# A drain of TensorE behind the products as the signal of fetched q and of sums, in the attention of a graph network

### What does this kernel compute?

```python
def gt_layer(x, ntype, etype, src, dst, Wk, Wq, Wv, Wa, Watt, Wmsg, pri, skip, g, b):
    n = x.shape[0]                                     # 6250 nodes, 128 wide, 8 heads of 16
    k = typed_linear(x, ntype, Wk).reshape(n, H, HS)
    q = typed_linear(x, ntype, Wq).reshape(n, H, HS)
    v = typed_linear(x, ntype, Wv).reshape(n, H, HS)
    kT = jnp.einsum('nhd,htdo->nhto', k, Watt)         # for each of 32 relations
    vT = jnp.einsum('nhd,htdo->nhto', v, Wmsg)
    kw = kT[src, :, etype]                             # 100000 edges, sorted by dst
    m = vT[src, :, etype]
    a = jnp.einsum('ehd,ehd->eh', kw, q[dst]) * pri[:, etype].T / SQRT_D
    att = edge_softmax(a, dst, n)
    msg = (m * att[:, :, None]).reshape(-1, H * HS)
    hag = jax.ops.segment_sum(msg, dst, num_segments=n)
    h = jax.nn.silu(typed_linear(hag, ntype, Wa))
    alpha = jax.nn.sigmoid(skip[ntype])[:, None]
    h = h * alpha + x * (1.0 - alpha)
    ...
    return (h - mu) * jax.lax.rsqrt(var + 1e-05) * g + b
# two such layers, then a dense layer, the residual and a layernorm
```

### What was edited?

In `fetch_q` and in `sum_quad` the last product of a group no longer carries the increment of the semaphore. A drain of TensorE is put behind the group, and the drain increments it. The counts are the same.

```diff
@@ fetch_q
                     for s in range(QUAD):
-                        ins = nc.tensor.matmul(bank[Q_BANK[at]][:, s * D:(s + 1) * D], onehotT[:, at, s],
+                        nc.tensor.matmul(bank[Q_BANK[at]][:, s * D:(s + 1) * D], onehotT[:, at, s],
                                                q_rows[:, bass.ds(tiles[s], 1), :].rearrange("p a n -> p (a n)"), start=True, stop=True)
-                    ins.then_inc(q_psum, 1)
+                    pe.drain().then_inc(q_psum, 1)
@@ sum_quad
                             ins = nc.tensor.matmul(into[:, s * SUMC:(s + 1) * SUMC], onehots[:, at, 2 * pair + s],
                                                    rows[:, block_.r, slot, RHS0:TABLE_ROW], start=True, stop=True)
-                        ins.then_inc(sum_psum, 1)
+                        pe.drain().then_inc(sum_psum, 1)
```

### Where does the old version spend its time?

One profiled execution on the slowest core, in us unless ns is written; L12 is line 12 of the kernel. 1 busy time (PEld: TensorE's weight loads), 2 busy tenths in 40 slices (PEclk: granted clock), 3 DMA queues, 4 the chain that ended last, 5 costly groups with the idle time before them and its releaser, 6 DMA issues.

```text
span 3745.8 us, 54391 instructions
## 1 busy us (share of the span) xinstructions
PE 2367.8 (63%) x11863; PEld 1727.2 (46%) x11954; DVE 2826.2 (75%) x7495; ACT 1698.2 (45%) x3970; POOL 2554.8 (68%) x2596
## 2 busy tenths in 40 slices
PE   2577777466666666666577767646666666666555
PEld 1233333455555555555333333345555555555443
DVE  7567666488878888887678878758888888887765
ACT  2567666133433343334366766613333334334445
POOL 4566664777777777774466656477777777777746
PEclk8889888577777777776699989967877777777666
DMA  8899997545555554445599999754454445444341
GB/s 160 347 409 410 416 415 316 165 140 137 142 144 140 139 142 137 133 133 144 126 409 370 398 403 401 315 153 133 134 137 133 132 137 138 133 133 132 96 142 42
DMA packets 338347, 783.59 MB, mean 209 GB/s; under 512 B 105387, under 2 KB 266315, under 8 KB 325519
## 3 DMA queue, kind: packets, MB, share of 16 engines
q0 software_dynamic: 110672, 651.37, 48.9%
q1 hardware_dynamic: 218899, 128.02, 13.4%
q10 hardware_dynamic: 8448, 0.53, 0.2%
HBM read 336.43 MB, written 573.52 MB: 243 GB/s over the span
## 4 chain that ended last, share of the span: by engine, by line
POOL 33%; DMA 22%; issue 17%; PE 12%; DVE 8%; ACT 4%; SPq 2%; DVEq 1%; POOLq 0%; ACTq 0%
POOL region L823 29%; DMA relation_table<-region,scatter_node 15%; DMA region<-relation_table,key_of 6%; PE bank L1316 3%; PE bank L1144 3%; ACT region L906 2%; PE bank L1299 2%; DVE sums L1793 2%; SPq L545 2%; PE bank L1174 1%; DVE region L1582 1%; POOL region_q L730 1%; DVEq L1782 1%; PE bank L1165 1%; DVE region_q L1764 1%
## 5 line engine op out<-in xcount | busy, mean ns | idle before, releaser
L823 POOL DMA_INDIRECT region<-relation_table,key_of x1664 | 1649.1, 991 | 517.5 <-issue 474.6
L1316 PE MATMUL bank<-region,arena 128*128 128x136 f32 x3328 | 791.3, 379 | 692.7 <-DVE sums L1793 587.2
L1316 PEld LDWEIGHTS bank<-region,arena 128*128 128x128 f32 x3328 | 625.3, 260 | 822.5 <-DVE sums L1793 738.4
L906 ACT COPY region<-bank 128x512 f32<-128x512 f32 x1152 | 622.9, 602 | 373.2 <-DMA relation_table<-region,scatter_node 225.8
L1582 DVE COPY region<-bank 128x512 f32<-128x512 f32 x896 | 584.4, 684 | 259.9 <-DMA relation_table<-region,scatter_node 175.3
L1299 PE MATMUL bank<-region_q 128*128 x3328 | 675.5, 369 | 149.0 <-DVE region_q L1764 78.2
L1144 PE MATMUL bank<-sums,arena 128*128 128x512 bf16 x1958 | 600.8, 415 | 264.0 <-ACT region L906 178.2
L1042 ACT ACTIVATE arena<-iota_free,minus_dst 128x128 f32<-128x128 f32 x1664 | 527.3, 387 | 373.5 <-PE bank L1316 369.7
L1299 PEld LDWEIGHTS bank<-region_q 128*128 128x128 f32 x3328 | 606.4, 272 | 188.9 <-issue 184.4
L1756 DVE TENSOR_TENSOR region<-bank,region 128x512 f32<-128x512 f32 x416 | 285.7, 687 | 373.7 <-DMA region<-relation_table,key_of 347.5
L1793 DVE TENSOR_TENSOR sums<-sums,bank 128x136 f32 x1664 | 470.9, 283 | 66.6 <-DVE sums L1793 34.4
(11 more groups left out here) (251 smaller groups left out, 2482.2 us busy)
## 6 DMA issues: line engine op xcount, KB each, us to landing
arena<-edge_places SPq DMA_DIRECT2D x416, 128.0 KB
region<-relation_table,key_of POOLq DMA_INDIRECT x1664, 3.0
arena<-run_breaks SPq DMA_DIRECT2D x416, 32.0 KB
region_q<-q_rows SPq DMA_DIRECT2D x6, 768.0 KB, 6.5
aggregated_rows<-one_less_alpha SPq DMA_DIRECT2D x17, 256.0 KB, 4.1
region<-aggregated_rows SPq DMA_DIRECT2D x16, 272.0 KB, 3.1
sums<-relation_weight_parts SPq DMA_DIRECT2D x32, 128.0 KB, 10.1
x_sorted<-arena SPq DMA_DIRECT2D x16, 256.0 KB, 12.1
```

The costliest lines, as they stand in the source:

```text
L823: pool.indirect_dma_start(out=rows[:, block_.r, q * QUAD + s], out_offset=None, in_=table, in_offset=bass.IndirectOffsetOnAxis(ap=key_of[: ...
L906: nc.scalar.copy(stage[:, r, :, k * HS:(k + 1) * HS], bank[TABLE_BANK + k % TABLE_BANKS][:, :].rearrange("p (t o) -> p t o", t=RT)).then_i ...
L1316: ins = nc.tensor.matmul(into[:, s * SUMC:(s + 1) * SUMC], onehots[:, at, 2 * pair + s], rows[:, block_.r, slot, RHS0:TABLE_ROW], start=Tr ...
```

### How long did it take before?

| | us |
|---|---|
| time, median of 3 (lowest, highest) | 3745.4 (3745.35, 3750.75) |
| the profiled execution's own time | 3747.59 |
| span of its profile | 3745.8 |
| TensorE busy with products (weight loads) | 2367.8 (1727.2) |
| VectorE busy | 2826.2 |
| ScalarE busy | 1698.2 |
| GpSimd busy | 2554.8 |
| mean granted clock of TensorE | 0.776 |

### What was expected?

GpSimd's gathers were taken to set the attention's pace, with most of TensorE's added drain time going into idle time. About 10 us after late gathers and a few in the tails were entered as 3745 + 9: 3754 us, range 3741 to 3785.

### Faster or slower?

Change in run time: +3.9%.

The changed kernel takes 3921.7 us (median of 10 runs, 3858.2 to 3931.1), the kernel before beside it 3747.2 us. The ratio is 1.0389, with a 95% interval of 1.0341 to 1.0437: clearly slower. The ratio is taken over the faster of the changed kernel's runs, which differ among themselves by 1.9%, so it stands for a loss of about 146 us where the two medians are 174 us apart.

The account below looks back on a forecast made before the run.

Parts of the forecast that it names:

- GpSimd set the pace before: In the attention, 1664 gathers at 1.30 us each, 5.2 us a quad, were said to set the pace.
- the change gives TensorE 0.6 to 1.1 us more a quad: Three drains a quad in the attention were said to add this to TensorE, 250 to 450 us in all.
- 4.6 us at the low clock: TensorE's time for a quad in the attention before the change, reckoned as about 2.07 + 2 x 1.27 us.
- a drain's own time: The cost of each drain itself on TensorE, estimated at 0.1 us without a profile row.
- The sum: The forecast total for the whole kernel: 3745 + 9, giving 3754 us.
- most of it goes into idle time: TensorE's added time in the attention was said to go mostly into its 692.7 + 149.0 us of idle time.
- a third more on GpSimd's 31.4 us: GpSimd's wait for TensorE after late gathers was said to grow by a third, 10 us reaching the end.
- 10 us and "a few" in the tails: 10 us from bursts after late gathers, plus a few us in two tails where VectorE waits for last sums.
- the 5.7% and 5.0% of the chain: TensorE's shares of the chain in the first attention, cited for the bursts after a late gather.
- The strongest way to the other side: Drains make TensorE the low-clock pace, 0.3 us over for some 200 quads, about 3805 us; no chance of its own.

### Why was the prediction wrong?

The main cause of the measured loss (medians of 3747.2 and 3921.7 us, 174 us apart) is that the drains make TensorE the slowest engine of the attention, by two effects that are both needed. They bring a quad of 16 short matmuls from 3.68 us joined to 5.96 us at TensorE's low clock of 1.2 GHz, against the 5.1 to 5.2 us in which GpSimd gathers a quad's rows; and they go along with a clock that stays low, 0.56 on the mean over the attention in place of 0.75. Each effect is shown to be needed by a run that took it away with all 1248 drains in place. With half of the fetch's products left out, the quad took 5.11 us, GpSimd's pace, at a clock of 0.50 throughout, and the time was 3754.6 us. With three products of each quad repeated, the clock rose to 0.93, and the time was 3751.9 us.

- **That GpSimd set the pace before, right.** 1664 gathers at 0.99 us and 0.30 us between them, and 31.4 us of waiting for TensorE. All variants that lost at most 15 us kept 24 to 35 us of that wait; the changed kernel had 188.0 us of it.
- **That the change gives TensorE 0.6 to 1.1 us more a quad, on top of 4.6 us at the low clock, wrong: this term was mis-sized.** A quad took 5.96 us and not 5.2 to 5.7, 1.36 us over the 4.6. One part had been put at nothing: the sequencer's load of eight tile numbers, 0.59 us and with its waits 0.77 us on every second quad, 0.38 us a quad. Before, 97% of it lay under queued products; a drain holds the sequencer, so it comes into the open. With three of four such loads put ahead of a drain the quad took 5.64 us and the kernel 3762.0 us, 160 of the 174 us back. The 4.6 us and the addition to it were off in opposite ways too. The 4.6 us counted three separate groups with their ends exposed (2.07 and twice 1.27 us), while a joined quad takes 3.68 us. Against that the drains add 0.54 us at the fetch and 1.35 us at the two pairs, and 2.28 us with the tile numbers. No row before showed a drain's own time, put at 0.1 us, and no run shows it by itself; what shows is that a stop with all that it exposes costs about 0.6 us.
- **That TensorE's clock stays as it was, wrong, and never said.** The sum took the low-clock rows for some of the time, about half, as before. With the drains, 49 of 70 windows of 25 us in the attention had a granted clock of 0.52 or less; before, none, the lowest being 0.57. At the full clock the drained quad takes 3.6 us in the changed kernel's own trace (a fetch of eight takes 1.15 us there in place of 2.07), well under GpSimd's pace. That the loss feeds on itself, since a TensorE that is behind finds no spell at the full clock in which to catch up, is how I read it and was not tested.
- **That most of it goes into idle time, and only a third more on GpSimd's 31.4 us reaches the end, wrong.** TensorE's 841.7 us of idle time before these products was an average over both clocks. A joined quad at the low clock left 5.2 - 3.7 = 1.5 us, and the change asked for 2.3. Idle time absorbs an addition only while each stretch has it or the lead of the other engines carries it over to the next. (The sum was also loose at its end: 10 us and "a few" in the tails were entered as 9, where the stretch from the last gather to TensorE's last sums alone grew by 37.0 us. And the 5.7% and 5.0% of the chain were those of 900 to 1300 us; over the whole first attention they are 7.0% and 5.1%.)
- **The strongest way to the other side, that TensorE goes over 5.2 us in the low-clock half and the time is 3805 us, is what happened,** with too small a price: 0.3 us over for some 200 quads, where it was 0.8 us over in 49 of 70 windows. It should have had a large chance, since the forecast's own figures, 4.6 us and up to 1.1 us more, already came to 5.7.
- **That only the signals' place changes nothing of note.** The forecast gave the later signal no term, and that was right: with the signals back on the last products and the drains behind them the kernel took 3912.1 us, a ratio of 1.0422, so no part of the loss that the runs can tell from noise is the signal's.

The cost is no sum of drains. The two behind the sums alone gave 3749.5 us, with 5.26 us a quad where two followed each other at the low clock, and the one behind the fetch alone 3749.8 us. Whether joined matmuls that fill the same 5.96 us at the low clock, without drains, would lose as much was not run.

The Trainium skill, "TensorE: Matmul & The Clock Gate", section "What's actually happening", says that the low clock is the default and that activity releases it. The runs agree among kernels that are alike in their drains: with drains, 12 short matmuls a quad had 0.50, 16 had 0.56 and 22 had 0.93; without, 16 had 0.75 and 22 had 0.88. That the drains lower the clock at 16 matmuls is shown, by 0.75 and 0.56. Why 22 with drains stand above 22 without, the runs do not tell; nor which of the gaps' places or lengths the clock answers to.

### What carries over to other kernels?

Price a drain on TensorE's queue as a stop of its sequencer: about 0.6 us a place in this kernel at the low clock, against groups that were joined, and on top of it all register loads that had been hidden under queued products; where a drain must stay, put such loads ahead of it (3762.0 us in place of 3921.7). Before saying that an engine's idle time takes an addition, compare its time for one step of the loop at the low clock with the pace of the slowest engine, and not the averages; take that time from start to start, since a group's length counts an end that overlaps the next group. And treat the granted clock as part of the answer: read it by stage in both traces, and reckon with both ways: with the same 1248 drains it was 0.50, 0.56 or 0.93 over the attention, by what was computed between them.

### What of the hardware was not expected

More work made a kernel faster. With all drains in place, three repeated products a quad took it from 3921.7 to 3751.9 us, as the clock in the attention went from 0.56 to 0.93. And the clock went down where products were taken away: 0.50 in all 70 windows with half of the fetch left out. The mean clock also goes with the time between runs of one and the same kernel: of the changed kernel one run took 3858.2 us at 0.689 over the span, another 3937.9 us at 0.664.
